# A graph layer on one core: later rounds for the node table, squares on ScalarE, and steeper group sizes

## The chip, the cores and the metric

The kernel is one launch on one core of a Trainium2 chip. The metric is device time in microseconds (us) of that core. The kernel before takes 713.88 us (median of three runs, 713.48 to 716.71).

## The reference, cut to what matters

There are 3125 nodes with 64 features and 53125 edges, sorted by `dst`. In the call the node numbers `src` are the rows that messages are summed into.

```python
h = jnp.maximum(_layernorm(x, axis=-1), 0.0)
row, col = src, dst
radial = jnp.sum(edge_attr_3 ** 2, axis=1, keepdims=True)
edge_in = jnp.concatenate([h[row], h[col], radial], axis=1)
e = jax.nn.silu(edge_in @ We1 + be1)
e = jax.nn.silu(e @ We2 + be2)
att = jax.nn.sigmoid(e @ Wa + ba)
e = e * att
agg = jax.ops.segment_sum(e, row, num_segments=h.shape[0])
node_in = jnp.concatenate([h, agg], axis=1)
out = x + jax.nn.silu(node_in @ Wn1 + bn1) @ Wn2 + bn2
```

`_layernorm` subtracts the mean of each row and divides by the root of the variance plus 1e-5. Everything is float32.

## The kernel before

**Three stages.** The product of `edge_in` with `We1` is split by sides: B is `h @ We1[64:128]`, one row per `dst` node, and A is `h @ We1[0:64]`, one row per `src` node.

1. *The opening* (0 to about 64 us). VectorE normalises x (`xs`, centred in `xc`, squares in `h`, sums in `stat`), TensorE transposes `h` and multiplies it by both halves of `We1` in eight *rounds* of eight blocks of 125 nodes (`table_products`, four rounds for B, then four for A), and each result is split into three bf16 parts (`high`, `left`, `mid`, `low`). The B parts are written to a table in HBM, `b_table`, by two stores on ScalarE's queue. The second store waits for the last B round.
2. *The stream.* The edges come in 104 *chunks* of 512 edges. For each chunk SyncE loads a window of `b_table`, VectorE makes a one-hot, TensorE picks the B rows (`b_products`), ScalarE copies them to one of six buffers (`copy_rows`, tile `rows`, at L750) and GpSimd issues four indirect DMAs (L674) that scatter the 512 rows to HBM, sorted by the block of their `src` node. A buffer is written again only when its scatters have landed, so ScalarE's copy of chunk c waits for the scatters of chunk c-6. The chunks are cut into six *groups* (`BINS`). A group's rows go to a buffer of its own (`binned`), which is first filled with zeros by a DMA on ScalarE's queue, and the places of its rows are worked out by VectorE and TensorE in four steps (`rank`: stages IN_BIN to ROWS_OF). Group 0 is ranked in the opening, group g+1 in four chunks each of the stream.
3. *The octets.* When all of a group is scattered, it is read back in *octets* of 8 times 128 rows (tile `back`, L527). There are 70. An octet passes through a pipeline of five steps that are spread over five *ticks*: tick k starts octet k (VectorE's `which_node`, L1022, once per tick), adds the A rows of octet k-2, and applies both layers, the gate and the sum by node up to octet k-4. So there are 74 ticks. After the last one, the node network works out the result (some 20 us).

**What sets the order.** Every engine runs one list, `events`, of chunks and ticks, written out by the program before anything runs. The octets of group g-1 are spread evenly over the chunks from the sixth of group g (`LAG` = 5) to the fifth of group g+1. For the last groups there may be few such chunks, and whatever ticks are not yet placed at chunk 103 stand behind it. With groups of 24, 20, 18, 16, 14 and 12 chunks, the groups have 15, 13, 12, 11, 10 and 9 octets; tick 51 (the first octet of group 4) stands behind chunk 97, tick 58 between chunks 102 and 103, and 15 ticks, 59 to 73, behind chunk 103.

**What stands in the stream besides.** `A_FROM` says behind which chunk the four A rounds begin (one round behind each of four chunks), `RANK_FROM` behind which chunk the ranking of group 1 begins: four steps behind four chunks, then group 2, and so on. Before, the A rounds stand behind chunks 1 to 4 and the ranking of group 1 behind chunks 2 to 5.

Of the kernel before, what the change touches and what calls it, by code (L numbers as in the profile page):

```python
# [5 lines left out]
def graph_layer(nc, x, src, dst, edge_attr, We1, be1, We2, be2, Wa, ba, Wn1, bn1, Wn2, bn2, out):  # L6
# [10 lines left out]
    ALU = mybir.AluOpType  # L17
    ACT = mybir.ActivationFunctionType
    AX = mybir.AxisListType

    NODES, F = x.shape
# [26 lines left out]
    assert NP * NB == NODES and CHUNKS <= P and FULL == CHUNKS - 1 and NODES + WIN <= ROWS  # L48


    BINS = [24, 20, 18, 16, 14, 12]
    NBINS = len(BINS)
    first_chunk = [sum(BINS[:g]) for g in range(NBINS + 1)]
    OCT = 8
# [41 lines left out]


    ROUNDS = [(side, g) for side in (1, 0) for g in range(len(GROUPS))]
    A_FROM = 1
    RANK_FROM = 2  # L100
    RANK_STEPS = 4

    ctx = ExitStack()
    with ctx:
# [6 lines left out]
        def sem(name):  # L111
            return ctx.enter_context(nc.semaphore(name))
# [186 lines left out]
        spread_in_psum = sem("spread_in_psum")  # L299
        windows_known = sem("windows_known")  # L300
        floats_made = sem("floats_made")
        var_made = sem("var_made")
        std_made = sem("std_made")
        h_made = sem("h_made")
# [377 lines left out]
        def _(act):  # L682
# [17 lines left out]
            act.wait_ge(x_in, 16)  # L700
            act.wait_ge(zeros_made, 1)
            zero_bin(0)
            act.wait_ge(var_made, 1)
            nc.scalar.activation(stat[:, 2, :], stat[:, 1, :], ACT.Sqrt).then_inc(std_made, 1)
            act.wait_ge(std_made, 1)
# [117 lines left out]
        def _(dve):  # L823
            seq = [0]

            def link(ins):

                seq[0] += 1
                ins.then_inc(dve_seq, 1)
                dve.wait_ge(dve_seq, seq[0])  # L830
# [14 lines left out]
            dve.wait_ge(x_in, 16)  # L845
            link(nc.vector.tensor_reduce(stat[:, 0, :], xs[:, :, :], axis=AX.X, op=ALU.add))
            link(nc.vector.tensor_scalar(stat[:, 0, :], stat[:, 0, :], 1.0 / F, None, ALU.mult))
            link(nc.vector.tensor_tensor(xc[:, :, :], xs[:, :, :],
                                         stat[:, 0, :].rearrange("p (b a) -> p b a", a=1).to_broadcast([NP, NB, F]),
                                         ALU.subtract))  # L850
            link(nc.vector.tensor_tensor(h[:, 0:NB, :], xc[:, :, :], xc[:, :, :], ALU.mult))
            link(nc.vector.tensor_reduce(stat[:, 3, :], h[:, 0:NB, :], axis=AX.X, op=ALU.add))
            nc.vector.tensor_scalar(stat[:, 1, :], stat[:, 3, :], 1.0 / F, EPS, ALU.mult, ALU.add).then_inc(var_made, 1)

            dve.wait_ge(blk_in_psum, 1)
            link(nc.vector.tensor_copy(blk_cols[:, :, :].rearrange("p c t -> p t c"),
                                       z2_ps[:, 0:TILES * CHUNKS].rearrange("p (t c) -> p t c", t=TILES)))

            dve.wait_ge(var_made, 1)
            dve.wait_ge(std_made, 1)  # L860
# [526 lines left out]
```

## Time and profile before

| | before |
|---|---|
| median of three runs | 713.88 us |
| profiled execution, its own time | 714.69 us |
| its span in the profile | 712.9 us |
| TensorE matmul busy | 466.4 us (65%) |
| VectorE busy | 458.3 us (64%) |
| GpSimd busy | 440.8 us (62%) |
| ScalarE busy | 230.2 us (32%) |
| granted TensorE clock, mean | 0.937 of full |
| scatters on GpSimd (L674) | 416, mean 1019 ns |
| ticks (L1022) | 70 rows, 209.9 to 673.8 us |

Times in the trace are from the start of the span. A row of the timeline is: start, duration, engine, line, operation, output from input with shapes, and in brackets how long the engine had been idle and what ended that. In a row of waits: who waited for whom, the sum, how many times, the longest. A chunk number isn't in a row; the rows of L750 and, four at a time, those of L674 are counted from the first one.

### The profile page before, as it was taken

The numbers are of one execution on the slowest core, as the hardware profiler recorded it, in microseconds if no ns is written. First come the engines' busy times: TensorE is split into PE (matmuls) and PEld (weight loads), VectorE is DVE, ScalarE is ACT, GpSimd is POOL, SyncE is SP. The second block draws the span as 40 slices with busy tenths as digits, with TensorE's granted clock in tenths as the row PEclk, the third lists the DMA queues.
The fourth block names the chain that finished last, engine by engine and source line by source line (L and its number), as shares of the span: only waits on it lengthen the run. The fifth ranks groups of instructions, "written<-read, shape, count | busy, mean of one in ns | idle before, by whom it ended". The sixth has DMA issues, their size and how long they took to land.

```text
span 712.9 us, 18923 instructions
## 1 busy us (share of the span) xinstructions
PE 466.4 (65%) x6522; PEld 376.6 (53%) x6523; DVE 458.3 (64%) x1036; ACT 230.2 (32%) x430; POOL 440.8 (62%) x467
## 2 busy tenths in 40 slices
PE   0463375554127876857777767876877787777765
PEld 0423333322116765746666656765767676666654
DVE  5873566664013678558776588674787878777771
ACT  2221110001013344334443344343344444444432
POOL 6302567777777777777777777777777777700000
PEclk9999999999999999889999989898799999999988
DMA  5731758774344334233344244433344322021001
GB/s 157 254 104 39 243 172 255 221 219 83 74 115 101 86 103 108 74 104 100 95 108 88 59 125 104 104 81 105 84 100 110 89 73 71 28 91 47 2 1 46
DMA packets 65747, 75.28 MB, mean 106 GB/s; under 512 B 26173, under 2 KB 40011, under 8 KB 65648
## 3 DMA queue, kind: packets, MB, share of 16 engines
q1 hardware_dynamic: 42565, 39.42, 24.0%
q10 hardware_dynamic: 9770, 20.70, 8.0%
q0 software_dynamic: 13312, 13.87, 6.0%
q8 instruction: 58, 0.95, 0.5%
q14 instruction: 42, 0.34, 0.2%
HBM read 38.24 MB, written 35.70 MB: 104 GB/s over the span
## 4 chain that ended last, share of the span: by engine, by line
POOL 51%; issue 20%; PE 12%; DVE 8%; DMA 4%; SPq 2%; ACT 2%; POOLq 0%; DVEq 0%; ACTq 0%
POOL binned L674 51%; PE z_ps L1275 2%; PE acc L1141 1%; PE za_ps L1258 1%; DMA b_table<-ab_parts 1%; DMA arena<-in_src_dram 1%; SPq L493 1%; PE za_ps L1266 1%; PE acc L1284 1%; DMA binned<-rows,row_of 1%; ACT e L764 1%; DMA back<-binned 1%; DVE bench L1034 1%; DVE bench L904 1%; DVE bench L888 1%
## 5 line engine op out<-in xcount | busy, mean ns | idle before, releaser
L674 POOL DMA_INDIRECT binned<-rows,row_of x416 | 424.1, 1019 | 174.6 <-issue 166.0
L1216 PE MATMUL p_ps<-window,onehot 122*128 122x65 bf16 x416 | 58.1, 210 | 115.0 <-issue 57.1
L750 ACT COPY rows<-p_ps 128x260 f32<-128x260 f32 x104 | 39.2, 377 | 242.6 <-DMA binned<-rows,row_of 130.8
L1216 PEld LDWEIGHTS p_ps<-window,onehot 122*128 122x128 bf16 x416 | 43.9, 107 | 129.3 <-issue 110.1
L1034 DVE TENSOR_TENSOR bench<-za_ps,back 128x512 f32<-128x512 f32 x70 | 48.3, 690 | 95.9 <-PE za_ps L1258 95.0
L1275 PE MATMUL z_ps<-we,e 128*128 128x128 f32 x560 | 90.7, 311 | 0.0
L1258 PE MATMUL za_ps<-ab_parts,bench 125*128 x1680 | 72.7, 207 | 23.7 <-ACT bench L777 14.2
L764 ACT ACTIVATE e<-za_ps,be_col 128x512 f32<-128x512 f32 x70 | 48.1, 688 | 114.8 <-PE za_ps L1266 114.6
L1275 PEld LDWEIGHTS z_ps<-we,e 128*128 128x128 f32 x560 | 76.0, 211 | 17.0 <-issue 17.0
L1258 PEld LDWEIGHTS za_ps<-ab_parts,bench 125*128 125x128 bf16 x1680 | 66.7, 107 | 33.7 <-issue 16.9
L1284 PE MATMUL acc<-message,bench 128*128 128x64 bf16 x560 | 68.3, 205 | 6.2 <-DVE message_low L1062 5.7
L777 ACT COPY bench<-turn_ps 128x1024 bf16<-128x1024 bf16 x70 | 69.7, 996 | 0.2 <-PE turn_ps L1232 0.2
L1284 PE MATMUL acc<-message_left,bench 128*128 128x64 bf16 x560 | 67.9, 205 | 0.0
L1284 PE MATMUL acc<-message_low,bench 128*128 128x64 bf16 x560 | 67.7, 202 | 0.0
L1219 PE MATMUL p_ps<-window,onehot 112*128 112x64 bf16 x832 | 63.0, 211 | 0.0
L1284 PEld LDWEIGHTS acc<-message,bench 128*128 128x128 bf16 x560 | 56.6, 105 | 8.2 <-issue 7.6
L1284 PEld LDWEIGHTS acc<-message_left,bench 128*128 128x128 bf16 x560 | 56.8, 106 | 0.0
L1284 PEld LDWEIGHTS acc<-message_low,bench 128*128 128x128 bf16 x560 | 56.4, 105 | 0.0
L757 ACT ACTIVATE e<-z_ps 128x512 f32<-128x512 f32 x70 | 42.0, 600 | 41.7 <-PE z_ps L1275 41.6
L1041 DVE TENSOR_TENSOR ewa<-e,wa 128x512 f32<-128x512 f32 x70 | 48.1, 686 | 10.3 <-ACT e L757 10.3
L1266 PE MATMUL za_ps<-ident,bench 128*128 128x128 f32 x280 | 50.3, 307 | 4.2 <-DVE bench L1034 1.6
L1219 PEld LDWEIGHTS p_ps<-window,onehot 112*128 112x128 bf16 x832 | 51.8, 110 | 0.3 <-issue 0.2
(190 smaller groups left out, 746.2 us busy)
## 6 DMA issues: line engine op xcount, KB each, us to landing
back<-binned SPq DMA_DIRECT2D x70, 260.0 KB
dst_bc<-dst_rows SPq DMA_DIRECT2D x104, 112.0 KB
binned<-rows,row_of POOLq DMA_INDIRECT x416
window<-b_table SPq DMA_DIRECT2D x104, 42.0 KB
binned<-zeros ACTq DMA_DIRECT2D x1, 3900.0 KB, 14.9
binned<-zeros ACTq DMA_DIRECT2D x1, 3380.0 KB, 13.5
binned<-zeros ACTq DMA_DIRECT2D x1, 3120.0 KB, 13.8
binned<-zeros ACTq DMA_DIRECT2D x1, 2860.0 KB
```

Source lines behind the costliest of these rows:

```text
L674: nc.gpsimd.indirect_dma_start(out=binned[g][:, :], out_offset=bass.IndirectOffsetOnAxis(ap=row_of[g][:, t:t + 1], axis=0), in_=rows[c % R ...
L757: nc.scalar.activation(e2[k % 2][:, :, :].rearrange("p t f -> p (t f)"), z2_ps[:, :], ACT.Silu).then_inc(e2_made, 1)
L764: nc.scalar.activation(e1[k % 2][:, :], za_ps[:, :], ACT.Silu, bias=be1_col[:, :]).then_inc(e1_made, 1)
L777: nc.scalar.copy(of_edge[k % 2][:, :], turn_bf[:, :]).then_inc(of_edge_made, 1)
L1034: nc.vector.tensor_tensor(z1[d][:, :].rearrange("p (t f) -> p t f", f=F), za_ps[:, :].rearrange("p (t f) -> p t f", f=F), back[k % PL][:, ...
L1041: nc.vector.tensor_tensor(ewa[d][:, :, :], e2[d][:, :, :], wa[:, :].rearrange("p (t f) -> p t f", t=1).to_broadcast([P, OCT, F]), ALU.mult ...
L1216: nc.tensor.matmul(p_ps[:, j * FW:(j + 1) * FW], onehot[s][0:K1, edges], window[s][0:K1, HI * F:PF + 1], start=(j == 0), stop=False)
L1219: last = nc.tensor.matmul(p_ps[:, j * FW:j * FW + F], onehot[s][0:WIN, edges], window[s][0:WIN, k * F:(k + 1) * F], start=False, stop=(j = ...
L1258: last = nc.tensor.matmul(za_ps[:, t * F:(t + 1) * F], of_edge[k % 2][0:NP, t * P:(t + 1) * P], a_of[k][t][i], start=(t == 0 and i == 0), ...
L1266: last = nc.tensor.transpose(za_ps[:, q * P:(q + 1) * P], z1[k % 2][:, q * P:(q + 1) * P], ident[:, :])
L1275: last = nc.tensor.matmul(z2_ps[:, q * P:(q + 1) * P], e1[k % 2][:, q * P:(q + 1) * P], we2[:, :], start=False, stop=(q == OCT // 2 - 1))
L1284: last = nc.tensor.matmul(acc[:, bass.ds(bins_of[k][t], F)], of_node[k % EH][:, t // 2, :, t % 2], part[:, t, :], start=False, stop=False)
```

## The change

There are three edits.

1. `BINS` goes from 24, 20, 18, 16, 14, 12 to 28, 24, 20, 16, 10, 6. The groups now have 17, 15, 13, 11, 8 and 6 octets, again 70 in all.
2. `A_FROM` goes from 1 to 8 and `RANK_FROM` from 2 to 8. The A rounds stand behind chunks 8 to 11, the ranking of group 1 behind chunks 8 to 11 too, that of group 5 ends behind chunk 27.
3. In the layernorm, the squares of the centred x are made by ScalarE (a `Square` activation) instead of VectorE, and VectorE's copy of `blk_cols`, which stood behind the variance, now stands before it.

```diff
-    BINS = [24, 20, 18, 16, 14, 12]
+    BINS = [28, 24, 20, 16, 10, 6]
...
-    A_FROM = 1
-    RANK_FROM = 2
+    A_FROM = 8
+    RANK_FROM = 8
...
             zero_bin(0)
+            act.wait_ge(xc_made, 1)
+            nc.scalar.activation(h[:, 0:NB, :], xc[:, :, :], ACT.Square).then_inc(xc_squared, 1)
             act.wait_ge(var_made, 1)
...
-            link(nc.vector.tensor_tensor(xc[:, :, :], xs[:, :, :],
-                                         stat[:, 0, :].rearrange("p (b a) -> p b a", a=1).to_broadcast([NP, NB, F]),
-                                         ALU.subtract))
-            link(nc.vector.tensor_tensor(h[:, 0:NB, :], xc[:, :, :], xc[:, :, :], ALU.mult))
-            link(nc.vector.tensor_reduce(stat[:, 3, :], h[:, 0:NB, :], axis=AX.X, op=ALU.add))
-            nc.vector.tensor_scalar(stat[:, 1, :], stat[:, 3, :], 1.0 / F, EPS, ALU.mult, ALU.add).then_inc(var_made, 1)
-
+            nc.vector.tensor_tensor(xc[:, :, :], xs[:, :, :],
+                                    stat[:, 0, :].rearrange("p (b a) -> p b a", a=1).to_broadcast([NP, NB, F]),
+                                    ALU.subtract).then_inc(xc_made, 1)
             dve.wait_ge(blk_in_psum, 1)
             link(nc.vector.tensor_copy(blk_cols[:, :, :].rearrange("p c t -> p t c"),
                                        z2_ps[:, 0:TILES * CHUNKS].rearrange("p (t c) -> p t c", t=TILES)))
+            dve.wait_ge(xc_made, 1)
+            dve.wait_ge(xc_squared, 1)
+            link(nc.vector.tensor_reduce(stat[:, 3, :], h[:, 0:NB, :], axis=AX.X, op=ALU.add))
+            nc.vector.tensor_scalar(stat[:, 1, :], stat[:, 3, :], 1.0 / F, EPS, ALU.mult, ALU.add).then_inc(var_made, 1)
```

VectorE in the opening, from the centred x to the reciprocal, before:

```order
L848 TENSOR_TENSOR xc<-xs,stat 125x1600
L851 TENSOR_TENSOR h<-xc 125x1600
L852 TENSOR_REDUCE stat<-h 125x25
L853 TENSOR_SCALAR stat<-stat 125x25
L856 CAST blk_cols<-z_ps 128x4x104
L861 RECIPROCAL stat<-stat 125x25
```

The same place now:

```order
L852 TENSOR_TENSOR xc<-xs,stat 125x1600
L856 CAST blk_cols<-z_ps 128x4x104
L860 TENSOR_REDUCE stat<-h 125x25
L861 TENSOR_SCALAR stat<-stat 125x25
L865 RECIPROCAL stat<-stat 125x25
```

The product is gone from VectorE and `blk_cols` has taken its place. On ScalarE, a `Square` of 125x1600 now stands ahead of the table load for the square root.

ScalarE from the second store of the table, before (L726 is the store, `rows<-p_ps` a chunk's copy, the casts of `ab_parts` the A rounds, `binned<-zeros` the zeros of a group that is about to be ranked):

```order
L726 DMA b_table<-ab_parts 125x1728
L750 COPY rows<-p_ps 128x260 x2
L716 CAST ab_parts<-acc 125x4x64 x2
L721 CAST ab_parts<-ab_left 125x8x64
L750 COPY rows<-p_ps 128x260
L716 CAST ab_parts<-acc 125x4x64 x2
L721 CAST ab_parts<-ab_left 125x8x64
L694 DMA binned<-zeros 128x13x520
L750 COPY rows<-p_ps 128x260
L716 CAST ab_parts<-acc 125x4x64 x2
L721 CAST ab_parts<-ab_left 125x8x64
```

The same place now:

```order
L730 DMA b_table<-ab_parts 125x1728
L754 COPY rows<-p_ps 128x260 x9
L720 CAST ab_parts<-acc 125x4x64 x2
L725 CAST ab_parts<-ab_left 125x8x64
L696 DMA binned<-zeros 128x15x520
L754 COPY rows<-p_ps 128x260
L720 CAST ab_parts<-acc 125x4x64 x2
L725 CAST ab_parts<-ab_left 125x8x64
L754 COPY rows<-p_ps 128x260
L720 CAST ab_parts<-acc 125x4x64 x2
L725 CAST ab_parts<-ab_left 125x8x64
```

Nine chunks now pass before the first A round instead of two, and the first A round shares its chunk with the first ranking step.

ScalarE at the last two chunks, before (`rows0` is chunk 102, `rows1` chunk 103; a tick is `e2`, `e1`, `att`, `bench`):

```order
L750 COPY rows0<-p_ps 128x260
L757 ACTIVATE e2_1<-z2_ps 128x512
L764 ACTIVATE e1_0<-za_ps,be1_col 128x512
L770 ACTIVATE att1<-logit1,ba_col 128x8
L777 COPY bench<-turn_ps 128x1024
L750 COPY rows1<-p_ps 128x260
```

The same place now:

```order
L754 COPY rows0<-p_ps 128x260
L761 ACTIVATE e2_1<-z2_ps 128x512
L768 ACTIVATE e1_0<-za_ps,be1_col 128x512
L774 ACTIVATE att1<-logit1,ba_col 128x8
L781 COPY bench<-turn_ps 128x1024
L761 ACTIVATE e2_0<-z2_ps 128x512
L768 ACTIVATE e1_1<-za_ps,be1_col 128x512
L774 ACTIVATE att0<-logit0,ba_col 128x8
L781 COPY bench<-turn_ps 128x1024
L754 COPY rows1<-p_ps 128x260
```

There are now two ticks (54 and 55) between the last two chunks where there was one (58). Behind chunk 103 stand ticks 56 to 73, which are 18, where before there were 59 to 73, which are 15. Tick 45, the first octet of group 3, stands right behind chunk 93; every chunk from 94 to 101 is followed by one tick.

## Rows read from the trace of the kernel before

**Rows 1.** The page's chain that ended last, share of the span by engine.

```profile
POOL 51%; issue 20%; PE 12%; DVE 8%; DMA 4%; SPq 2%; ACT 2%; POOLq 0%; DVEq 0%; ACTq 0%
```

**Rows 2.** Timeline of GpSimd (POOL): first scatters of chunks 0, 24, 30, 92; last scatter.

```profile
64.74 1.19 POOL L674 DMA_INDIRECT binned<-rows,row_of  x1 [40.66 <-issue]
...
198.83 0.95 POOL L674 DMA_INDIRECT binned<-rows,row_of  x1 [0.30 <-issue]
...
229.60 0.96 POOL L674 DMA_INDIRECT binned<-rows,row_of  x1 [0.30 <-issue]
...
558.54 0.95 POOL L674 DMA_INDIRECT binned<-rows,row_of  x1 [0.30 <-issue]
...
621.34 1.39 POOL L674 DMA_INDIRECT binned<-rows,row_of  x1 [0.31 <-issue]
```

**Rows 3.** Waits of GpSimd's scatters for ScalarE's copies: sum, times, longest.

```profile
POOL binned L674 <- ACT rows L750: 8.6, 4, 4.3
```

**Rows 4.** Timeline of ScalarE: the copies of chunks 2, 6, 68 and 103.

```profile
69.91 0.37 ACT L750 COPY rows<-p_ps 128x260 f32<-128x260 f32 x1
...
99.02 0.38 ACT L750 COPY rows<-p_ps 128x260 f32<-128x260 f32 x1 [2.20 <-PE p_ps L1219]
...
405.64 0.38 ACT L750 COPY rows<-p_ps 128x260 f32<-128x260 f32 x1 [4.86 <-DMA binned<-rows,row_of]
...
610.61 0.38 ACT L750 COPY rows<-p_ps 128x260 f32<-128x260 f32 x1 [0.36 <-PE p_ps L1219]
```

**Rows 5.** Timeline of VectorE (DVE): ticks 28, 47, 50, 60, 61, 62, 69.

```profile
412.76 0.68 DVE L1022 TENSOR_TENSOR bench<-count_bf,node_no 128x1024 bf16<-128x1024 bf16 x1
...
542.36 0.68 DVE L1022 TENSOR_TENSOR bench<-count_bf,node_no 128x1024 bf16<-128x1024 bf16 x1
...
560.11 0.68 DVE L1022 TENSOR_TENSOR bench<-count_bf,node_no 128x1024 bf16<-128x1024 bf16 x1
...
620.62 0.68 DVE L1022 TENSOR_TENSOR bench<-count_bf,node_no 128x1024 bf16<-128x1024 bf16 x1
...
627.99 0.68 DVE L1022 TENSOR_TENSOR bench<-count_bf,node_no 128x1024 bf16<-128x1024 bf16 x1
...
632.76 0.68 DVE L1022 TENSOR_TENSOR bench<-count_bf,node_no 128x1024 bf16<-128x1024 bf16 x1
...
673.80 0.68 DVE L1022 TENSOR_TENSOR bench<-count_bf,node_no 128x1024 bf16<-128x1024 bf16 x1
```

**Rows 6.** The chain in order of time: the second store of the B table.

```profile
49.52 8.65 DMA b_table<-ab_parts
```

**Rows 7.** Timeline of VectorE in the opening, from the centred x on.

```profile
14.77 1.96 DVE L848 TENSOR_TENSOR xc<-xs,stat 125x1600 f32<-125x1600 f32 x1
16.76 3.45 DVE L851 TENSOR_TENSOR h<-xc 125x1600 f32<-125x1600 f32 x1
20.25 1.82 DVE L852 TENSOR_REDUCE stat<-h 125x25 f32<-125x1600 f32 x1
...
22.34 1.06 DVE L856 CAST blk_cols<-z_ps 128x416 bf16<-128x416 f32 x1
23.43 0.31 DVE L861 RECIPROCAL stat<-stat 125x25 f32<-125x25 f32 x1
```

**Rows 8.** Timeline of ScalarE in the same stretch.

```profile
14.48 1.48 ACT L699 ACTIVATE arena<-arena 104x1536 f32<-104x1536 f32 x1 [8.68 <-DMA arena<-in_edge_attr_dram]
...
15.98 1.28 ACT L704 ACT_TABLE_LOAD   x1
22.45 0.22 ACT L704 ACTIVATE stat<-stat 125x25 f32<-125x25 f32 x1 [5.19 <-DVE stat L853]
```

**Rows 9.** Timeline of GpSimd in the same stretch: the addition of the squared coordinates.

```profile
18.60 2.86 POOL L613 TENSOR_TENSOR arena<-arena 104x512 f32<-104x512 f32 x1
```

**Rows 10.** Groups by line: the product that ranking makes, groups 0 and 1.

```profile
L904 DVE TENSOR_TENSOR bench<-tri,tot_bf 96x2400 bf16<-96x2400 bf16 x1 | 2.7, 2655 | 0.0
L904 DVE TENSOR_TENSOR bench<-tri,tot_bf 80x2000 bf16<-80x2000 bf16 x1 | 2.2, 2240 | 0.0
```

More of the change, by code:

```diff
@@ L301, in graph_layer @@
         floats_made = sem("floats_made")
+        xc_made = sem("xc_made")
+        xc_squared = sem("xc_squared")
         var_made = sem("var_made")
```

## The prediction

> **What bounds the kernel now.** I read the chain of waits first. Half of it is GpSimd [rows 1], so I went to GpSimd's timeline, counted its scatters in fours, and laid the copies and the ticks beside them. The reader is to see two clocks. GpSimd starts at 64.74 us and ends at 621.34 + 1.39 = 622.73 us [rows 2]; call this end E. In between it hardly rests: 5.13 us per chunk while no tick runs (229.60 - 198.83 over 6 chunks), 5.31 us with ticks (558.54 - 229.60 over 62 chunks), 5.37 us over the last twelve ((622.73 + 0.30 - 558.54)/12) [rows 2]. It waited for ScalarE's copies only 8.6 us in four places [rows 3], all but 0.3 us of it at chunks 3, 4 and 5.
>
> The second clock is the ticks. Where every tick has one chunk beside it they come 5.92 us apart (560.11 - 542.36 over 3), and with no chunk 5.86 us apart (673.80 - 632.76 over 7) [rows 5]. So ticks cost more than a chunk costs GpSimd, and can't be hurried. At the end both clocks meet: tick 60 is at 620.62, 2.1 us before E, and tick 61, the first of the last group, at 627.99, 5.3 us after E [rows 2, 5]. A pitch of 5.86 would have put tick 61 at 626.5, so it lost only 1.5 us waiting for the scatter. From tick 69 (673.80) to the end of the span (712.9) are 39.1 us, the last four ticks and the node network. The end before is thus E + 90.2 us.
>
> **The squares.** Their product holds VectorE from 16.76 to the sum at 20.25, 3.49 us [rows 7]. ScalarE squares 1536 columns in 1.48 us [rows 8], so 1600 in 1.54 us; with two handovers of about 0.05 us the sum starts at 18.4, 1.85 us earlier. Meanwhile `blk_cols` (1.06 us) runs on VectorE in the time of the square, and the gap in which it stood before, from the root's end (22.45 + 0.22) to the reciprocal (23.43) [rows 7, 8], shrinks from 0.76 to about 0.1. That makes 2.5 us. The table load for the root (1.28 us) [rows 8] now follows the square and ends near 19.7, still ahead of the sum's end at 20.3, so it is hidden; were it not, it costs at most 1.3 us.
>
> That the product costs VectorE 3.45 us is itself a finding: the subtraction of the same size takes 1.96 us [rows 7], and while the product ran, GpSimd's addition ran beside it from 18.60 on [rows 9]. If a product without that neighbour cost 1.96 us, the edit would be worth only 2.5 - 1.5 = 1.0 us; here it takes one side of the contest away. The Trainium skill, "ScalarE: Activation LUTs" (Rules for kernel authors), speaks against this edit: products belong on VectorE. The Trainium skill, "SBUF — State Buffer" (on the shared port pair), says that a VectorE instruction with two SBUF inputs and a GpSimd instruction that reads SBUF shut each other out; the trace's 3.45 against 1.96 us agree. By the first page alone the sum would end 1.5 us later, by the second it stands.
>
> Against the 2.5 us stands group 0, which grows from 24 to 28 chunks and is ranked in the opening. The ranking product, 2400 columns, becomes 2800 at (2.655 - 2.240)/400 = 1.04 ns a column [rows 10], +0.4 us. The smaller steps (in-bin flags, totals) I put at +0.1 and the first two place pieces, 448 columns instead of 480, at -0.2. All of these stand before the last B round's parts and so before the store at 49.52 [rows 6]. The remaining places, 5 pieces instead of 3, run under the 8.65 us of that store and the window loads after it, which cover them. Net -2.2 us for the first scatter (bounds: 0, if something else held the store; -3.0).
>
> **The moved rounds.** The 8.6 us of waits lie at chunks 3 to 5, where A rounds and group 1's ranking stand between copies: chunk 2 to chunk 6 takes 29.1 us (99.02 - 69.91) [rows 4], while GpSimd, at 0.95 + 0.30 us a scatter [rows 2], needs 4 x 5.0 = 20 us. Of the 8.6 us, 0.3 us is issue gap each time, so 7.4 us can go. In the new order GpSimd has a lead of chunks behind it when the block comes. The six buffers allow a lead of up to 6 x 5.0 less a chunk, 25 us; chunk 8 also needs its window loaded, which I have no row for here, and I take 15.5 us as the lead that is left. The block costs more now, since all four A rounds and larger pieces fall into it: the fourth round adds between nothing and a quarter of the 29.1 us (7.3), and I take 5.3, 34.4 us in all. GpSimd passes four chunks in 4 x 5.4 us in it, so the lead falls by 12.8 to about 3 us, with the low point near chunk 11. I take 0.5 us of new wait (bounds 0 and 7.4). The zeros of group 1 leave later too, but GpSimd needs them only at chunk 28. Later rankings end behind chunk 27, long before use.
>
> First octets: tick 0 now stands behind chunk 34 and not 30, so four more chunks pass at 5.13 instead of 5.31: -0.7 us. Sum for GpSimd: E = 622.7 - 2.2 - 7.4 + 0.5 - 0.7 = 612.9 us, 9.8 us earlier.
>
> **The tail.** The new groups make the last one short (6 octets), but the ticks that lead to it have no room. Group 3 (11 octets) can't start before chunk 87 is scattered, 16 chunks before E: 612.9 - 16 x 5.37 = 527.0. Then:
> - Chunk 93's copy waits for that scatter. If the ticks are on time it comes with the landing, as chunk 68's did (it waited 4.86 us for one [rows 4]), 1 to 2 us after the last scatter; but group 2 has 13 ticks in 16 chunks, 13 x 5.92 = 77 us and three more chunks' work in 16 x 5.31 = 85, so a few us of lateness may stand there. I take 3.5 us (1 to 5): 530.5.
> - Tick 45 stands behind it. Tick 28, the same case, came 7.1 us after chunk 68's copy (412.76 - 405.64) [rows 4, 5], since its first octet is loaded behind SyncE's windows: 537.6.
> - Tick 46 follows at 4.8 us, as tick 62 after tick 61 [rows 5]; 47 to 54 at 5.92 with a chunk each: 589.7. Tick 55 at 5.86: 595.6. Tick 56, behind chunk 103, at 5.92: 601.5.
> - Ticks 57 to 69 at 5.86: 601.5 + 13 x 5.86 = 677.7. Then 39.1: 716.8 us.
>
> So the end is at E + 103.9 instead of E + 90.2. Tick 64, the first of the last group, falls near 648, though its rows are in by 618: shrinking the last group gives nothing, for it was the wait at tick 61 (1.5 us) and nothing more that a shorter group could take away. The tail gives back 13.7 us, GpSimd's side gains 9.8. Chunk 103's copy (610.61) came 1.7 us behind tick 58, which is two pitches before 620.62 [rows 4, 5]; it now comes behind tick 55, near 597.4, while GpSimd wants it at about 606, so E isn't held up.
>
> Span 716.8, plus 1.8 (714.69 - 712.9) is 718.6 for a profiled execution, 3.9 above its own 714.69; applied to the median, which is 0.8 us lower than that execution, 717.8. I say 718.
>
> **Rivals.**
> - *The last group pays in full* (the other side). If ticks could catch up, tick 64 would come at E + 5.3 and the end 4.8 + 4 x 5.86 + 39.1 us later, E + 72.6 = 685.5, 687 as a time. For it speaks only that fewer rows are left after E; against it, 64 - 45 = 19 ticks would have to fit between chunk 87's scatter and E + 5.3, 91 us, at 4.8 us each, which rows 5 don't show anywhere but directly after a wait. It decides from a pitch below 5 us. Chance 4%.
> - *Group 3 starts promptly.* If tick 45 comes 5.3 us after chunk 87's scatter, as tick 61 after E [rows 2, 5], it saves 5.3 us: 712.7, no change. Against it, SyncE still loads windows there, which at tick 61 it didn't. 13%.
> - *The moved block stalls GpSimd.* The lead is only 3 us by my count; if it runs out, up to 7.4 us return: 725. 15%.
> - *The opening is held by something else* than the layernorm (a load, group 0's larger zeros of 4420 KB): 720. 8%.
>
> **How the numbers follow.** The forecast has 60%, its own range 714 to 722. Within 0.5% (about what a measurement can tell from no change) is 710.3 to 717.4. Faster than that: the first rival and a slice of the second and of errors in the pitch (0.2 us over 25 ticks are 5 us), 13%. Same: 36%, mostly the forecast's lower part and the second rival. Slower: 51%. The range of 8 in 10 reaches from 710 to 726.
>
> **What would show it.** First scatter near 62.5; no waits of GpSimd for copies at chunks 3 to 5 and at most a small one near chunk 11; last scatter near 613; tick 45 near 538; and from there 25 ticks without a wait of VectorE for a load, tick 64 thirty us after E. If ticks after 45 come closer than 5.8 us, or GpSimd ends later than 617, the prediction is wrong in that step.

## The result

The changed kernel takes 723.8 us (median of four runs, 721.05 to 725.19) against 713.68 us for the kernel before: a ratio of 1.013, 95% interval 1.0084 to 1.0177. It is slower, as forecast, and by about twice the 0.6% forecast: 723.8 us lies outside the forecast's own range (714 to 722) and inside the wide one (710 to 726). Timed again beside other kernels it gave 1.010 (1.007 to 1.013). Ratios leave out the few executions in a slower state of the core (two of 23 of the kernel before in that second timing), so they can differ by 0.1% from the quotient of two medians. The profiled execution took 721.05 us with a span of 719.0 us; it was the fastest of the four.

The chain that ended last (the profile follows the work back from the last instruction), share of the span by engine, in the changed kernel:

```profile
POOL 33%; PE 24%; issue 17%; DVE 14%; SPq 4%; DMA 4%; ACT 3%; POOLq 0%; DVEq 0%; ACTq 0%
```

GpSimd was 51% of the chain before [rows 1]. TensorE's share has doubled from 12% to 24%: the end of the chain has left GpSimd for the ticks. For 538 to 625 us alone the chain shows it (first before, then after; share of the stretch by engine and line; the view ends at 240 characters, and behind them the second line has only VectorE's shares, under 1% each):

```profile
by line: POOL binned L674 69.0%; issue 26.0%; DMA binned<-rows,row_of 3.0%; DMA back<-binned 2.9%; POOLq L104 1.7%; POOLq L634 0.2%; POOLq L638 0.1%; SPq L526 0.0%; POOLq L679 0.0%
```

```profile
by line: issue 19.8%; PE z_ps L1279 18.4%; PE za_ps L1262 14.4%; PE za_ps L1270 10.9%; DVE bench L1038 8.1%; PE z_ps L1277 5.4%; PE acc L1288 5.2%; PE turn_ps L1236 5.0%; ACT e L768 4.0%; PE p_ps L1220 2.9%; PE p_ps L1223 2.6%; DVE message_
```

Before, that stretch was GpSimd's scatters, up to chunk 103's, and only the load of the last group's first octet (`back`) of the rest. After, no scatter is in it. The chain of the changed kernel leaves GpSimd much earlier, behind chunk 82's scatters (two rows of the chain in order of time: the third of them, and the flight of the fourth):

```profile
498.13 0.96 POOL binned L676
499.39 3.97 DMA binned<-rows,row_of
```

ScalarE's copy of chunk 88 waited 3.1 us for that landing, since it writes the same buffer. From there the chain goes by the ticks, which follow each other from tick 40 on, and by SyncE's loads at tick 45.

VectorE's ticks in the changed kernel (timeline; ticks 45, 46, 54, 55, 56, 64, 69), beside [rows 5]:

```profile
538.66 0.68 DVE L1026 TENSOR_TENSOR bench<-count_bf,node_no 128x1024 bf16<-128x1024 bf16 x1
...
543.57 0.68 DVE L1026 TENSOR_TENSOR bench<-count_bf,node_no 128x1024 bf16<-128x1024 bf16 x1
...
591.47 0.68 DVE L1026 TENSOR_TENSOR bench<-count_bf,node_no 128x1024 bf16<-128x1024 bf16 x1
...
597.24 0.68 DVE L1026 TENSOR_TENSOR bench<-count_bf,node_no 128x1024 bf16<-128x1024 bf16 x1
...
604.25 0.68 DVE L1026 TENSOR_TENSOR bench<-count_bf,node_no 128x1024 bf16<-128x1024 bf16 x1
...
650.75 0.68 DVE L1026 TENSOR_TENSOR bench<-count_bf,node_no 128x1024 bf16<-128x1024 bf16 x1
...
679.83 0.68 DVE L1026 TENSOR_TENSOR bench<-count_bf,node_no 128x1024 bf16<-128x1024 bf16 x1
```

Then GpSimd's last scatter, and ScalarE's copies of chunk 11 (where the lead over GpSimd is small), 93 and 103 (the counterparts of [rows 2] and [rows 4]):

```profile
611.91 1.02 POOL L676 DMA_INDIRECT binned<-rows,row_of  x1 [0.31 <-issue]
```

```profile
118.96 0.38 ACT L754 COPY rows<-p_ps 128x260 f32<-128x260 f32 x1 [6.47 <-PE p_ps L1223]
...
530.81 0.38 ACT L754 COPY rows<-p_ps 128x260 f32<-128x260 f32 x1 [0.36 <-PE p_ps L1223]
...
598.76 0.38 ACT L754 COPY rows<-p_ps 128x260 f32<-128x260 f32 x1 [0.21 <-PE p_ps L1223]
```

GpSimd's waits for copies (sum, times, longest), the counterpart of [rows 3]:

```profile
POOL binned L676 <- ACT rows L754: 2.1, 7, 0.3
```

The 2.1 us are seven ordinary issue gaps of 0.3 us: not one real wait is left. GpSimd ends at 611.91 + 1.02 = 612.93 us, 9.8 us earlier than before, and the kernel ends 719.0 - 612.9 = 106.1 us after that, where it was 90.2.

The opening, VectorE's and ScalarE's timelines (compare [rows 7] and [rows 8]) and GpSimd's addition ([rows 9]):

```profile
14.99 1.95 DVE L852 TENSOR_TENSOR xc<-xs,stat 125x1600 f32<-125x1600 f32 x1
16.87 1.08 DVE L856 CAST blk_cols<-z_ps 128x416 bf16<-128x416 f32 x1
18.65 1.82 DVE L860 TENSOR_REDUCE stat<-h 125x25 f32<-125x1600 f32 x1 [0.70 <-ACT h L706]
```

```profile
16.98 1.54 ACT L706 ACTIVATE h<-xc 125x1600 f32<-125x1600 f32 x1 [0.67 <-DVE xc L852]
18.53 1.28 ACT L708 ACT_TABLE_LOAD   x1
20.83 0.22 ACT L708 ACTIVATE stat<-stat 125x25 f32<-125x25 f32 x1 [1.02 <-DVE stat L861]
```

```profile
18.83 1.40 POOL L615 TENSOR_TENSOR arena<-arena 104x512 f32<-104x512 f32 x1
```

The square takes 1.54 us, `blk_cols` runs in its time, the table load is hidden behind the sum. GpSimd's addition takes 1.40 us where it took 2.86: the contest between it and VectorE's product is gone, on both sides. Whether they meet at all is not fixed, however. In one execution of the kernel before with an earlier load (below) they missed each other, and the product took 1.82 us (VectorE, then GpSimd's two additions):

```profile
16.14 1.82 DVE L851 TENSOR_TENSOR h<-xc 125x1600 f32<-125x1600 f32 x1
```

```profile
18.70 1.06 POOL L611 TENSOR_TENSOR arena<-arena 104x512 f32<-104x512 f32 x1
19.84 1.44 POOL L613 TENSOR_TENSOR arena<-arena 104x512 f32<-104x512 f32 x1
```

From the start of `xc` to the reciprocal are 8.66 us in the kernel before (8.52 in the kernel with the new groups alone), 6.17 in the changed kernel and 6.77 in that execution. So the edit is worth 2.5 us where the two meet and some 0.6 us where they don't.

### The profile page after: what moved, and what is told of

The parts are those of the page before. It is cut to its first block, busy times and chain, and to the rows that moved or that the text cites. A ratio compares the mean times of both kernels' runs of the same rounds, so it can differ in the third digit from the quotient of the medians.

```text
span 719.0 us, 18944 instructions
## 1 busy us (share of the span) xinstructions
PE 466.5 (65%) x6529; PEld 375.7 (52%) x6529; DVE 456.2 (63%) x1037; ACT 232.6 (32%) x431; POOL 438.6 (61%) x467
## 4 chain that ended last, share of the span: by engine, by line
POOL 33%; PE 24%; issue 17%; DVE 14%; SPq 4%; DMA 4%; ACT 3%; POOLq 0%; DVEq 0%; ACTq 0%
POOL binned L676 33%; PE z_ps L1279 4%; PE za_ps L1262 4%; PE za_ps L1270 3%; SPq L495 3%; DVE bench L1038 2%; DVE bench L892 2%; DVE bench L908 2%; ACT e L768 1%; PE acc L1288 1%; PE z_ps L1277 1%; PE turn_ps L1160 1%; DMA arena<-in_src_dram 1%; DMA b_table<-ab_parts 1%; PE acc L1145 1%
## 5 line engine op out<-in xcount | busy, mean ns | idle before, releaser
L754 ACT COPY rows<-p_ps 128x260 f32<-128x260 f32 x104 | 39.1, 376 | 255.5 <-DMA binned<-rows,row_of 129.5
L1038 DVE TENSOR_TENSOR bench<-za_ps,back 128x512 f32<-128x512 f32 x70 | 48.3, 690 | 95.1 <-PE za_ps L1262 88.5
L1262 PE MATMUL za_ps<-ab_parts,bench 125*128 x1680 | 71.0, 205 | 18.6 <-ACT bench L781 8.5
L1288 PE MATMUL acc<-message,bench 128*128 128x64 bf16 x560 | 67.0, 204 | 6.7 <-DVE message_low L1066 6.7
L1288 PE MATMUL acc<-message_left,bench 128*128 128x64 bf16 x560 | 66.6, 202 | 0.0
L1288 PE MATMUL acc<-message_low,bench 128*128 128x64 bf16 x560 | 66.4, 202 | 0.0
L1223 PE MATMUL p_ps<-window,onehot 112*128 112x64 bf16 x832 | 64.7, 214 | 0.0
L1288 PEld LDWEIGHTS acc<-message,bench 128*128 128x128 bf16 x560 | 55.8, 104 | 8.3 <-issue 7.9
L1288 PEld LDWEIGHTS acc<-message_left,bench 128*128 128x128 bf16 x560 | 56.1, 105 | 0.0
L1288 PEld LDWEIGHTS acc<-message_low,bench 128*128 128x128 bf16 x560 | 55.7, 104 | 0.0
L1004 DVE TENSOR_SCALAR onehot<-dst_bc,win_row 112x512 bf16<-112x512 int16 x104 | 34.8, 353 | 31.6 <-DMA dst_bc<-dst_rows 31.3
## 6 DMA issues: line engine op xcount, KB each, us to landing
binned<-zeros ACTq DMA_DIRECT2D x1, 4420.0 KB, 16.7
binned<-zeros ACTq DMA_DIRECT2D x1, 3900.0 KB, 15.5
```

The lines of the kernel that those rows point to most:

```text
L754: nc.scalar.copy(rows[s][:, :, :].rearrange("p t f -> p (t f)"), p_ps[:, 0:TILES * FW]).then_inc(p_copied, 1)
L1038: nc.vector.tensor_tensor(z1[d][:, :].rearrange("p (t f) -> p t f", f=F), za_ps[:, :].rearrange("p (t f) -> p t f", f=F), back[k % PL][:, ...
L1223: last = nc.tensor.matmul(p_ps[:, j * FW:j * FW + F], onehot[s][0:WIN, edges], window[s][0:WIN, k * F:(k + 1) * F], start=False, stop=(j = ...
L1262: last = nc.tensor.matmul(za_ps[:, t * F:(t + 1) * F], of_edge[k % 2][0:NP, t * P:(t + 1) * P], a_of[k][t][i], start=(t == 0 and i == 0), ...
L1288: last = nc.tensor.matmul(acc[:, bass.ds(bins_of[k][t], F)], of_node[k % EH][:, t // 2, :, t % 2], part[:, t, :], start=False, stop=False)
```

## The experiments

All but the last of these were timed against the kernel before on the same chip. A time in us is the median of a kernel's runs, a ratio is to the kernel before.

**The changed kernel again.** No edit.

> The changed kernel unaltered, timed again in more rounds. My sum gave 718.6 us for its profiled execution and that execution took 721.05, while the median of four runs was 723.8 against 713.7 before. Theory (run-to-run spread sits in the tick stream, the sum is 2 to 3 us short): median between 720 and 724. Rival (the four runs were high by chance): 718 to 720. In the profile: GpSimd's last scatter ends 612 to 614 us, tick 45 near 538, tick 69 near 680.

Measured: 722.81 us, 1.010 (1.007 to 1.013). In its profile the last scatter ends at 613.91, tick 45 is at 539.31, tick 69 at 679.50. So the four runs were not high by chance, and by the two ratios my sum is some 3 to 5 us short.

**The new groups alone.**

```diff
-    BINS = [24, 20, 18, 16, 14, 12]
+    BINS = [28, 24, 20, 16, 10, 6]
```

> The kernel before with the new groups (28, 24, 20, 16, 10, 6) alone; rounds behind chunks 1 and 2 and squares on VectorE as before. Theory (the serial ticks from tick 45 on set the end, at GpSimd's end plus 104 to 106): GpSimd keeps its waits of 7 to 9 us at chunks 3 to 5 and ends at 622 to 624 us; span 727 to 730, time 729 to 733, so 2.2 to 2.6% slower than before. Rival (a shorter last group saves the ticks behind the last scatter): 695 to 700.

Measured: 734.1 us, 1.0253 (1.0223 to 1.0284). GpSimd waits 11.5 us for copies (more than expected; group 1 now has 24 chunks, and the product of its ranking 2400 columns instead of 2000), ends at 622.07, and tick 69 is at 695.61. The profiled execution was the slowest of six (737.57 us); its end came 113.7 us after GpSimd's, not 104 to 106. Tick 45 was at 554.80, 16.7 us behind chunk 87's scatter where the changed kernel has 11.4, so the ticks ran late there before group 3 began, and the theory's hand-over at chunk 87 was not what held them. The shorter last group saves nothing; the groups by themselves cost 18 us. The rival is out by 34 us.

**The squares alone.** The layernorm's edit in the kernel before, groups and rounds as before.

> The kernel before with the squares on ScalarE alone, old groups and old rounds. Theory: the sum of squares starts at 18.4 us instead of 20.25 and the reciprocal 2.5 us earlier, all of which arrives at the first scatter (62.2 instead of 64.7) and at the end, since group sizes are balanced there: 711 us, 0.3 to 0.4% faster. Rival (the table's store or the ticks hold the end): no change, 713.7.

Measured: 714.94 us against 716.53, 0.9987 (0.9967 to 1.0007): no change that can be told. Its trace shows where the gain went (GpSimd's first scatter; its last; VectorE's tick 69):

```profile
62.42 1.19 POOL L676 DMA_INDIRECT binned<-rows,row_of  x1 [39.58 <-issue]
...
619.74 0.96 POOL L676 DMA_INDIRECT binned<-rows,row_of  x1 [0.31 <-issue]
```

```profile
673.30 0.68 DVE L1026 TENSOR_TENSOR bench<-count_bf,node_no 128x1024 bf16<-128x1024 bf16 x1
```

The first scatter is 2.3 us earlier, near the 2.5 expected, the last one 2.0 us, tick 69 only 0.5 us. Tick 47 was still 1.5 us earlier than before (540.89 against 542.36), tick 50 only 0.25 us (559.86 against 560.11), and from there to tick 60 both kernels took 60.5 us. The stretches from tick 48 to 49, 49 to 50 and 53 to 54 of this kernel (duration, busy time of each engine with counts, granted clock, DMA share, GB/s):

```profile
546.77:552.81 6.04, 4.62 (x81) 3.91 (x81) 4.90 (x10) 2.85 (x6) 4.51 (x6) 1.00 0.42 104
552.81:559.86 7.05, 5.84 (x81) 5.34 (x81) 4.90 (x11) 2.84 (x6) 5.52 (x6) 0.76 0.21 57
583.62:591.00 7.38, 6.02 (x81) 5.41 (x81) 4.89 (x10) 2.85 (x6) 5.86 (x6) 0.77 0.23 63
```

With as many matmuls in each, the ticks at a clock of 0.76 are a microsecond longer than the one at 1.00; tick 49 to 50 took 5.98 us in the kernel before, at 1.00. So one such dip gave most of the gain back. It could, because in this execution the chain that ended last leaves GpSimd at 464.7 us, behind a scatter of chunk 74, and goes by the ticks from there, where before it passed through chunk 103. The sum had taken GpSimd's end to set the kernel's. One trace of each kernel doesn't settle half a percent, and the interval doesn't exclude a gain of 0.3%; what stands is that 2 us in the opening arrive at GpSimd's end and not surely at the kernel's.

**The late rounds taken back.**

```diff
-    A_FROM = 8
-    RANK_FROM = 8
+    A_FROM = 1
+    RANK_FROM = 2
```

> The changed kernel with the rounds moved back: A rounds behind chunks 1 to 4, ranking from chunk 2, new groups and squares on ScalarE kept. Theory (the late rounds save the waits at chunks 3 to 5, 8 to 10 us with this first group, and all of it reaches the end, because tick 45 hangs on chunk 87's scatter): 731 to 734 us, 1.2 to 1.5% slower than the changed kernel. Rival (the gain on GpSimd's side is lost again in the ticks, as the 2 us of the squares alone were): 723 to 726.

Measured: 730.67 us, 1.0208 (1.0171 to 1.0244), about 1.1% slower than the changed kernel. GpSimd waits 11.8 us for copies and ends at 623.8 instead of 612.93, tick 45 comes at 552.02 instead of 538.66. So the late rounds are worth 10.9 us at GpSimd's end and, by the ratios, 5 to 8 us of the time (a little less than the 1.2 to 1.5% expected): the ticks are fed by scatters that come earlier, chunk 87's at 539.3 here and 527.3 there. The rival (723 to 726) is out.

**The old groups with the other two edits.** A first group of 24 chunks leaves room only for a ranking from chunk 4.

```diff
-    BINS = [28, 24, 20, 16, 10, 6]
+    BINS = [24, 20, 18, 16, 14, 12]
...
-    RANK_FROM = 8
+    RANK_FROM = 4
```

> Old groups (24, 20, 18, 16, 14, 12), squares on ScalarE, A rounds behind chunks 8 to 11 and ranking from chunk 4 (a first group of 24 leaves no room for a later start). Theory (rounds and squares are good by themselves, only the groups are bad): no wait of GpSimd at chunks 3 to 5 above 1 us, its last scatter near 613, time 704 to 707, 1.0 to 1.3% faster than before. Rival (the ticks are the bound at the end in any case, so a gain on GpSimd's side is lost): 711 to 714.

Measured: 708.98 us, 0.9909 (0.9877 to 0.9942). GpSimd has no real wait, ends at 617.35 (I expected 613), and the span ends at 707.8, 90.5 us later, the old distance. The mechanism holds and its size was too large by some 4 us: chunks 6 to 13, beside the rankings and A rounds, cost GpSimd 5.35 us each though it never waits for a copy. In time that was 2 to 5 us short of the 704 to 707 expected. Rounds and squares make the kernel about 0.9% faster; the steeper groups turn that into 1.0 to 1.3% slower.

**Groups that fall less steeply.**

```diff
-    BINS = [28, 24, 20, 16, 10, 6]
+    BINS = [28, 22, 18, 14, 12, 10]
```

> The changed kernel with groups 28, 22, 18, 14, 12, 10: first group, rounds and squares as in the change, but the later groups fall less steeply. By the same sum: GpSimd ends near 613 us; tick 53 (first octet of group 4) comes 9 us after chunk 93's scatter, 54 us before that end; tick 69 at 613 - 54 + 9 + 16 x 5.9 = 662, or by group 3 (chunk 81, 10 to 13 us behind it, 26 ticks) 613 - 118 + 13 + 154 = 662. Span 662 + 39 = 701, time 702 to 706, 1.2 to 1.6% faster than before. Chunk 103's copy stands behind tick 59 with a margin near zero. Rival (what made the changed kernel slow is the bigger first group or the late rounds, not the steepness): 718 to 724 as the changed kernel.

Measured: 714.77 us, 0.9983 (0.9954 to 1.0012). Neither theory: better than the changed kernel by 1.2%, but 10 us short of what the same sum gave that had worked for the changed kernel. Its twelve executions reach from 711.3 to 720.6, and the profiled one took 719.09. GpSimd's waits for copies in it:

```profile
POOL binned L676 <- ACT rows L754: 17.7, 12, 7.2
```

Three of them, at chunks 101, 102 and 103, are 1.4, 6.3 and 7.2 us; the ticks between those chunks had fallen behind. Where they fell behind is seen at the first tick of each group. Around tick 43, the first octet of group 3, in this kernel (GpSimd's last scatter of chunk 81, which completes the group; the ticks 42 and 43; SyncE's load of octet 43):

```profile
495.83 1.03 POOL L676 DMA_INDIRECT binned<-rows,row_of  x1 [0.30 <-issue]
```

```profile
508.59 0.68 DVE L1026 TENSOR_TENSOR bench<-count_bf,node_no 128x1024 bf16<-128x1024 bf16 x1
...
521.38 0.68 DVE L1026 TENSOR_TENSOR bench<-count_bf,node_no 128x1024 bf16<-128x1024 bf16 x1
```

```profile
515.81 0.34 SPq L497 DMA_DIRECT2D window<-b_table  x1
516.19 0.39 SPq L498 DMA_DIRECT2D onehot<-extra_rows  x1
516.90 1.29 SPq L529 DMA_DIRECT2D back<-binned  x3
```

The group was complete at 496.9 us; SyncE issued the load only at 516.9, behind the windows of two later chunks, because its list puts the first load of a group at that group's first tick. Tick 43 comes 12.8 us after tick 42, where other ticks with two chunks take 7.9 us or more. The same gaps, of 13.8 to 14.0 us, stand in the kernel before, at ticks 15, 28 and 40. There the copies keep a lead of 20 to 26 us over GpSimd from chunk 30 to chunk 98 and the gaps cost nothing; here a first group of 28 chunks leaves the same 70 octets less time, and the lead falls from 24 us at chunk 60 to 15 at chunk 80, 8 at chunk 93 and 0.8, where GpSimd waits, at chunk 101. What the gaps cost is seen beside the next kernel, which differs in the load alone: ticks 17, 31 and 43 are 5.4, 7.8 and 13.8 us later here, and the end 14.9. My sum had left that out.

**The load one tick earlier, in four kernels.** SyncE may now load the next group's first octet one tick ahead:

```diff
-                    while loaded <= min(k + 2, first_octet[bin_of_octet[k] + 1] - 1):
+                    while loaded <= min(k + 2, max(first_octet[bin_of_octet[k] + 1] - 1, min(k + 1, NOCT - 1))):
```

In the less steep groups:

> The groups 28, 22, 18, 14, 12, 10 with the same early load. In the run without it the ticks ran late from group 2 on, each group's first tick came 12 to 14 us after the one before instead of 7, and GpSimd waited 14 us for the last three chunks' copies. Theory (three such gaps of 5 to 6 us put the ticks behind): with the early load those gaps shrink to 7 to 8 us, GpSimd's late waits go, and the time is 702 to 706. Rival (the ticks start too late after a first group of 28 chunks whatever the loads do): 711 to 715.

Measured: 705.35 us, 0.9864 (0.9832 to 0.9895). The load is issued at 500.28, tick 43 follows tick 42 by 7.1 us (500.44 and 507.57):

```profile
500.28 0.34 SPq L529 DMA_DIRECT2D back<-binned  x1
```

```profile
500.44 0.68 DVE L1026 TENSOR_TENSOR bench<-count_bf,node_no 128x1024 bf16<-128x1024 bf16 x1
...
507.57 0.68 DVE L1026 TENSOR_TENSOR bench<-count_bf,node_no 128x1024 bf16<-128x1024 bf16 x1
...
661.74 0.68 DVE L1026 TENSOR_TENSOR bench<-count_bf,node_no 128x1024 bf16<-128x1024 bf16 x1
```

GpSimd has no wait at the end, its last scatter ends at 613.86, tick 69 is at 661.74 (the sum had said 662) and the span ends at 702.1. One line of SyncE's list is worth 1.2% here. The rival (711 to 715) is out. This version beats both kernels. Even here the chain leaves GpSimd at 426.8 us, behind a scatter of chunk 68, so the ticks hold the end and not GpSimd.

In the changed kernel:

> The changed kernel with SyncE loading the first octet of a group one tick earlier, ahead of the window loads that it stood behind. Theory (each group's first tick comes late by 3 to 6 us because its load stands behind window loads in SyncE's list; only from group 3 on does it count, since earlier gaps are taken up by the ring's slack): tick 45 comes 2 to 4 us earlier relative to chunk 87's scatter and the time falls to 718 to 720. Rival (the load isn't what tick 45 waits for, or the earlier load delays the windows): no change, 722 to 724, or slower.

Measured: 721.31 us, 1.0101 (1.0059 to 1.0142), not to be told from the changed kernel's 1.010. In the trace tick 45 comes at 535.79, 7.0 us after chunk 87's last scatter (528.84) instead of 11.4 us (538.66 after 527.31), so 4.4 us sooner relative to it, and tick 69 at 677.27. So tick 45 did wait for its load, but the 2.6 us at tick 69 are within the spread of the runs, and the time expected (718 to 720) was not reached. GpSimd waited 0.9 us for chunk 11's copy in this execution.

In the kernel before:

> The kernel before with nothing changed but SyncE's earlier load of each group's first octet. In the trace of before, groups' first ticks 15, 28 and 40 came 13 to 15 us after the tick ahead of them, but the ring of six buffers still held 22 to 24 us of lead. Theory (such a gap costs nothing where the lead takes it up; only tick 51 and 61 can gain, 1 to 2 us): 711 to 714, within 0.4% of before. Rival (each gap costs its 5 us): 695 to 700.

Measured: 715.45 against 715.54 us, 1.0007 (0.9979 to 1.0035). Ticks 15, 28 and 40 now come 8.9, 8.5 and 9.7 us after the tick ahead instead of 13.9, 14.0 and 13.8, and the time is the same: the gaps cost nothing where the lead takes them up, as the theory says. In this execution the first scatter came at 61.40, 3.3 us earlier than in [rows 2] with the same opening: the second store of the table was issued 1.3 us earlier and took 6.75 us where [rows 6] has 8.65.

In the old groups with late rounds and squares:

> Old groups, late rounds, squares on ScalarE, and the earlier load. old_groups alone gave 709.0, GpSimd ended at 617.35 and the end came 90.5 us after it. Theory: the load adds 1 to 2 us of gain at ticks 51 and 61: 706 to 708, no better than the groups 28, 22, 18, 14, 12, 10 with the early load (705.35). Rival (ticks have slack to give here as they did there): 700 to 703.

Measured: 709.82 us, 0.9872 (0.9824 to 0.9919), beside 0.9909 (0.9877 to 0.9942) without it; the intervals overlap. By ratio it stands with the less steep groups (0.9864), which the theory allowed, though its median is 2 us above the 706 to 708 expected and its four executions reach from 706.7 to 713.4. In its profile (the slowest of the four) tick 60 is at 613.60 and tick 61 only at 625.12: the ticks run ahead of GpSimd, whose last scatter ends at 618.43, and wait for it. There is nothing more for them to gain there.

**Lighter ticks.** In the changed kernel the third part of the messages is left out: VectorE's `message_low` and a third of the products of the sum by node, so that sum lacks its smallest part.

```diff
-            for i, part in enumerate((upper(message[d]), upper(message_left[d]), message_low[d])):
+            for i, part in enumerate((upper(message[d]), upper(message_left[d]))):
```

> The changed kernel without the third part of the messages: each tick loses one VectorE subtraction of 0.69 us (message_low) and 8 of 24 products on TensorE, so the sum by node lacks its smallest part. Theory (from tick 45 on the end is set by ticks in a row, each bound by the instructions in it): GpSimd's last scatter stays at 611 to 614 us, the pitch of ticks 57 to 69 falls from 5.8 to between 5.0 and 5.3 us, and the end comes 28 x 0.5 to 0.8 = 15 to 22 us earlier, span 697 to 704. Rival (GpSimd's end sets the end, ticks wait for it): span unchanged but for 2 us.

Measured, in a single execution: span 726.7 us, 7.7 us *longer*. GpSimd ends at 612.19, so what I said of it holds (with one wait of 3.8 us, at chunk 103); what I said of the pitch does not. Ticks 57 to 69 go from 616.98 to 686.56, 5.80 us each, as in the changed kernel (5.82). So neither the instruction that was taken from VectorE nor the products that were taken from TensorE held a tick up. In the chain between 538 and 625 us above, `acc` (L1288) has 5.2% and `message_low` under 1%; the large shares are `z_ps`, `za_ps`, VectorE's addition to `za_ps` (L1038, 8.1%) and issue. TensorE in one quiet tick of the fast version (timeline, without the weight loads, and with the first of the 24 rows of L1288):

```profile
645.64 0.37 PE L1277 MATMUL z_ps<-be_rows,ones_bf 3*128 3x512 bf16 x1 [1.13 <-ACT e L768]
645.94 1.16 PE L1279 MATMUL z_ps<-we,e 128*128 128x128 f32 x8
647.48 0.86 PE L1262 MATMUL za_ps<-ab_parts,bench 125*128 x24 [0.38 <-issue]
648.18 0.20 PE L1288 MATMUL acc<-message,bench 128*128 128x64 bf16 x1
...
649.13 0.66 PE L1270 MATMUL za_ps<-ident,bench 128*128 128x128 f32 x4
649.62 0.61 PE L1236 MATMUL turn_ps<-ident_bf,bench 128*128 128x128 bf16 x8
```

In this tick VectorE's addition runs from 648.38 to 649.07, and ScalarE's `e` that the next tick's `z_ps` needs from 649.82 to 650.51, so the turn goes from TensorE to VectorE, back to TensorE, to ScalarE and back. TensorE itself shows two larger gaps, 1.13 us and 0.38 us. The first is put down to ScalarE's `e`, but that instruction ended at 644.80, 0.84 us earlier; what stands between on TensorE's own list is the loading of eight block numbers into registers, and before the second gap's product the making of addresses. Take away a third of `acc` (about 0.3 us) and the products after it still wait for VectorE's addition to `za_ps`, which the trace of the lighter kernel shows as a gap of 0.30 us before L1267 (the counterpart of L1270). I read the pitch as this turn plus TensorE's two gaps; this was argued from the trace, and not tested by moving the register loads.

Against the changed kernel the lighter one is 3.3 us late at tick 45, 6.4 at tick 56, 6.7 at tick 69 and 7.7 at the end. Some of its ticks last 7 us and more. Its stretches from tick 45 on (duration, busy time of each engine with counts, granted clock, DMA share, GB/s):

```profile
541.90:546.80 4.90, 3.49 (x48) 3.35 (x49) 4.23 (x9) 2.07 (x5) 3.99 (x4) 0.50 0.32 87
546.80:554.40 7.60, 6.84 (x80) 5.70 (x78) 4.26 (x9) 3.26 (x6) 5.77 (x7) 0.65 0.30 82
554.40:560.30 5.90, 4.39 (x73) 3.68 (x73) 4.25 (x10) 2.90 (x6) 4.68 (x5) 1.00 0.34 91
560.30:567.40 7.10, 5.79 (x73) 5.17 (x73) 4.26 (x9) 2.91 (x6) 5.27 (x7) 0.76 0.23 58
```

At a granted clock of 1.00 (2.4 GHz) a tick takes 5.9 us; where the mean is 0.76, with part of the tick at 1.2 GHz, 7.1 us. The same stands in the changed kernel, ticks 55 to 56, 56 to 57 and 57 to 58:

```profile
597.20:604.20 7.00, 5.91 (x81) 5.41 (x81) 4.62 (x9) 2.78 (x6) 5.48 (x6) 0.76 0.22 63
604.20:610.00 5.80, 4.14 (x69) 3.47 (x69) 4.65 (x9) 2.50 (x5) 4.58 (x5) 1.00 0.28 73
610.00:616.30 6.30, 4.93 (x63) 4.51 (x64) 4.71 (x9) 1.95 (x4) 2.32 (x3) 0.73 0.21 70
```

## Why the prediction was right, and where it was short

- *The squares and the opening.* The first scatter was forecast at 62.5 and came at 63.1; the reciprocal came 2.3 us earlier instead of 2.5 (21.16 against 23.43). Of these 2.3 us the first scatter got 1.6. From the reciprocal to the second store are 27.2 us in the changed kernel, 26.5 to 26.8 in the three profiles with the same layernorm and a first group of 24 chunks, and 26.1 before. So group 0's larger ranking, put at 0.3 us, took 0.4 to 0.6, and another 0.4 to 0.7 us went there for a cause that stays open. The other executions of kernels with the square on ScalarE have their first scatter at 61.8 to 63.0. The prediction's other case, a product without its neighbour, did come up in one execution of the kernel before with the earlier load: 1.82 us where it said 1.96. So that the full 2.5 us is gained depends on GpSimd's addition meeting the product. What also didn't hold is that this gain alone is seen in the time: 0.9987 (0.9967 to 1.0007).
- *The moved rounds.* Forecast: 7.4 us of waits gone, a lead of 15.5 us at chunk 8 and 3 us near chunk 11, 0.5 us of new wait. Measured: all the waits gone, a lead of 17.6 us at chunk 8, 1.45 us at chunk 11 and 1.1 us at chunk 13 (from the copy's end to the scatter; where GpSimd does wait it is 0.8 us), no new wait. It was closer to the edge than I thought: the same block cost 0.9 us of wait at chunk 11 with the earlier load.
- *GpSimd's end* was forecast at 612.9 and measured at 612.93. That it fits to 0.1 us is luck: the first scatter came 0.6 us late and the missing wait gave 0.5 back, and the stretches between moved by more than that. Chunks 2 to 12 took 52.4 us where they had taken 61.5, chunks 12 to 24 took 65.0 where they had taken 62.3 (the sum had no change there), and small differences further on made up for it. In the kernel with the old groups, where the sum was the same, it was 4 us off.
- *The tail.* Chunk 87's scatter: forecast 527.0, measured 527.31. Chunk 93's copy: 530.5 and 530.81. Tick 45: 537.6 and 538.66. Tick 54: 589.7 and 591.47. Tick 56: 601.5 and 604.25. Tick 69: 677.7 and 679.83. The end after it: 39.1 and 39.2. The step that the forecast rests on, that the ticks from 45 on follow each other without rest and that a shorter last group saves nothing, is shown by this and by the kernel with the new groups alone. Tick 64 came at 650.75, 38 us after GpSimd's end (the sum gave 35; the "thirty" among the signs does not follow from it). One thing is different from the account: chunk 87's scatter held nothing up, if narrowly. Chunk 93's copy came 3.5 us after it, as I had taken it, but behind TensorE's product (its row above), because the ticks were late already; the chain last passed GpSimd at chunk 82, and the ticks from 40 on already stood in a row. Tick 45 then waited for SyncE, which loaded its octet at 534.33, behind a window at 533.24.
- *The terms that were mis-sized* are the pitch of the ticks and the step to the median. For the pitch I took 5.86 to 5.92 us as fixed. Between ticks 55 and 56 it was 7.0 us with the clock at 0.76. That is 1.1 us of the 2.1 by which tick 69 was late; the other 1.1 were there at tick 45. The larger part of the gap between my 718 and the median of 723.8 is elsewhere, in the step from the profiled execution to the median: I took 0.8 us off, as in the kernel before, and it was 2.8 us more. The other three executions ended 1.5 to 4.1 us later than the profiled one (720.5 to 723.1 us of span) at a lower mean clock (0.933 to 0.936 against 0.945). But in the six of the second timing the highest mean clock (0.950) goes with the longest span (721.8 us) and 0.940 with the shortest (718.4), so the mean clock doesn't explain the spread, and its cause stays open. What traces show is that a single tick costs a microsecond more at a clock of 0.76, and a forecast from one execution's pitch has to allow for that; I had taken 0.2 us over 25 ticks as an error of both signs.
- *The rivals.* "The last group pays in full" is out, by the groups alone (734 us where it asked for under 700). "The moved block stalls GpSimd" is out. "Group 3 starts promptly" named a real delay: with the earlier load tick 45 came 4.4 us sooner after its scatter, and I was right that SyncE's window loads held it; it didn't happen in the changed kernel because nothing in the change moves that load. Its price of 5.3 us was not there to be had: the earlier load brought tick 69 only 2.6 us forward and left the ratio at 1.010. "The opening is held by something else" is out for the most part: the first scatter moved with the layernorm, if by less.

By parts: groups alone 1.0253; groups and squares 1.0208; all three 1.010 to 1.013; rounds and squares without the groups 0.9909. The change as a whole lost because one of its three parts costs 18 us alone (14 to 16 on top of the other two) and the other two bring about 6 to 11.

## What to carry to other kernels

When two pipelines run side by side, one feeding the other, write down for each hand-over the time at which its data are ready plus all the work of the second pipeline that is left after it, and take the largest of these sums. Shrinking the last hand-over helps only while it is the largest; here it already equalled the one before it. A buffer that must be free again is a hand-over too: in the changed kernel the chain crossed over at one of those, chunk 82's scatters for chunk 88's copy. And look at whose list the load of a hand-over stands on: a gap that the ring of buffers hides today is paid as soon as another change uses up the lead.

## What the runs showed of the hardware that I had not expected

- Less work on TensorE did not make its ticks faster. Without a third of the sum's products the granted clock between 540 and 612 us was 0.86, against 0.95 in the changed kernel, and the span was 7.7 us longer. Just before, TensorE had waited for the first octet of group 3, and the clock of the next stretch was 0.50. This is one execution, so that the missing products caused the lower clock is not shown, and between ticks 56 and 69 it was 0.93 in both. What is shown is that a tick with a chunk beside it takes 7.0 to 7.6 us where the clock is 0.65 to 0.77 and 5.9 to 6.0 us at 1.00; without a chunk it is 6.3 us at 0.73 and 5.8 us at 1.00.
- Taking VectorE's product away from beside GpSimd's addition halved the addition, 2.86 to 1.40 us, and a product that met none took 1.82 us where the other took 3.45. Two additions stood beside the long product, from 17.47 and from 18.60 us; the first took its usual 1.05 us, and only the second got longer. The Trainium skill, "SBUF — State Buffer", on the shared port pair, has the loser of such a meeting wait for the whole of the other instruction; the traces agree in that both sides got shorter when one was taken away. One row shows the whole wait: in the kernel before with the earlier load, GpSimd's instruction on 64 elements (L605) started 0.20 us behind VectorE's `xc` and took 1.78 us, where it takes 0.30 when it starts first, and ended 0.15 us behind `xc`.
- A square of 1600 columns on ScalarE took 1.54 us, less than the 1.82 us of VectorE's undisturbed product of the same size. So the advice of the Trainium skill, "ScalarE: Activation LUTs" (Rules for kernel authors), to keep products on VectorE, which it bases on bf16 with a single source, does not hold for this float32 case with two inputs in SBUF.
